# P times V in two runs instead of four, twelve buffers for P, the experts' matrices streamed in at the end

## The edit

P times V of an example is done in two runs, nine tiles in slot 8 and four in slot 12. P gets 12 buffers instead of 5, and V 22 places instead of 18. The experts' matrices lose their place in SBUF: each is loaded, once P times V of the last example has released its buffer, into one of eight of the buffers of P, by eight transfers of 512 KB on the queue of SyncE. The chunks behind the last example wait for the matrix that they use. The order of the slots, the slots in which the context is cut, and those of some put-off pieces of the tail (a list cut from the diff) are set anew. The last pair's product with the experts' matrices is done in halves of 256 columns instead of 512.

```diff
--- before.py
+++ after.py
@@ -27,8 +27,9 @@
 
 V_UNITS = [(0, 1), (2,), (3, 4), (5,), (6, 7), (8,), (9, 10), (11, 12)]
 V_USES = len(V_UNITS)
-V_RING = 18
-PROBS = 5
+V_RING = 22
+
+PROBS, LAST_AT = TILES - 1, (B - 1) * TILES
 SP = S + 1
 VW = D + 1
 PAIRS = H // 2
@@ -77,27 +78,27 @@
 
 
 SLOTS = [
-    [D0, k_(0, 0), D1, D2, T, k_(0, 1), S0, v_(0), S1],
-    [D0, D1, S0, D2, a_(0, 0), T, a_(0, 1), S1],
-    [D0, a_(0, 2), D1, S0, a_(0, 3), S1, a_(0, 4), D2, T],
-    [S0, D0, v_(1), a_(0, 5), S1, D1, D2, a_(0, 6), k_(1, 0), a_(0, 7), T],
-    [S0, D0, k_(1, 1), D1, S1, a_(1, 0), a_(1, 1), pv_(0), D2, a_(1, 2), a_(1, 3), T],
-    [NS, v_(2), a_(1, 4), S0, D0, v_(3), D1, D2, a_(1, 5), T, S1, a_(1, 6)],
-    [D0, S0, D1, D2, k_(2, 0), a_(1, 7), k_(2, 1), pv_(1), T, S1],
-    [D0, a_(2, 0), D1, a_(2, 1), v_(4), S0, S1, a_(2, 2), a_(2, 3), v_(5), a_(2, 4), D2, T],
-    [D0, S0, k_(3, 0), S1, a_(2, 5), a_(2, 6), D1, pv_(2), a_(2, 7), D2, T],
-    [D0, a_(3, 0), k_(3, 1), v_(6), a_(3, 1), D1, S0, D2, a_(3, 2), S1, a_(3, 3), T],
-    [D0, v_(7), a_(3, 4), S0, D1, a_(3, 5), S1, D2, a_(3, 6), a_(3, 7), T],
-    [D0, D1, D2, S0, S1, T, XT],
-    [D0, D1, S0, S1, Q, D2, T, M, pv_(3)],
+    [k_(0, 0), D0, D1, k_(0, 1), D2, T, S0, S1],
+    [S0, D0, D1, D2, v_(0), S1, a_(0, 0), a_(0, 1), T],
+    [D0, D1, S0, D2, a_(0, 2), a_(0, 3), S1, v_(1), a_(0, 4), a_(0, 5), T],
+    [D0, S0, a_(0, 6), D1, k_(1, 0), S1, D2, a_(0, 7), k_(1, 1), T],
+    [S0, D0, D1, a_(1, 0), D2, v_(2), a_(1, 1), S1, a_(1, 2), T],
+    [S0, a_(1, 3), a_(1, 4), D0, D1, D2, S1, T, a_(1, 5)],
+    [a_(1, 6), S0, v_(3), a_(1, 7), k_(2, 0), D0, k_(2, 1), S1, D1, a_(2, 0), D2, NS, T],
+    [v_(4), a_(2, 1), v_(5), a_(2, 2), D0, D1, S0, a_(2, 3), S1, D2, a_(2, 4), T, k_(3, 0)],
+    [S0, D0, S1, a_(2, 5), D1, k_(3, 1), a_(2, 6), D2, pv_(0), a_(2, 7), T],
+    [D0, a_(3, 0), a_(3, 1), S0, v_(6), S1, a_(3, 2), D1, a_(3, 3), D2, T],
+    [S0, a_(3, 4), S1, D0, D1, D2, a_(3, 5), T],
+    [S0, D0, v_(7), D1, D2, a_(3, 6), T, XT, S1],
+    [a_(3, 7), S0, D0, S1, Q, M, D1, pv_(1), D2, T],
 ]
 
 
-PV_TILES = [(0, 1, 2), (3, 4, 5), (6, 7, 8), (9, 10, 11, 12)]
-
-
-CUTS = {t: [] for t in range(TILES)} | {4: [(1, 2)], 6: [(1, 3), (2, 0)], 9: [(2, 1)]}
-RSTD_SLOT = 6
+PV_TILES = [(0, 1, 2, 3, 4, 5, 6, 7, 8), (9, 10, 11, 12)]
+
+
+CUTS = {t: [] for t in range(TILES)} | {4: [(1, 2)], 5: [(1, 3)], 7: [(2, 0)], 11: [(2, 1)]}
+RSTD_SLOT = 10
 
 
 
@@ -132,12 +133,12 @@
 FILL_AT = {n: [sum(list(FILL.values())[:i]) + j for j in range(FILL[n])] for i, n in enumerate(FILL)}
 SUMS_AT = dict(zip(("hidden", "down0", "down1", "down2"), range(QUADS)))
 
-T_SLOT = dict(zip(T_PE, [0, 1, 2, 3, 4, 5, 6, 7, 9, 10, 11, 12, 13, 14, 15, 17, 18]))
...
+T_SLOT = dict(zip(T_PE, [0, 1, 2, 3, 4, 5, 6, 7, 8, 10, 11, 12, 13, 14, 15, 17, 18]))
+
...
 
 T_DRAIN = {
     "o_turned": ("dve", "on"), "on_turned": ("act", "onT1"), "cross_out": ("dve", "x1"),
@@ -196,7 +197,6 @@
         sq, sk, sv, so = (sb(f"s{n}", [P, KC, C]) for n in "qkvo")
         w_router = sb("w_router", [P, KC, E])
         w_gate = sb("w_gate", [P, KC, HID])
-        w_down = sb("w_down", [P, KH, E * C])
 
         ctx_raw = sb("ctx_raw", [P, KC, GMAX])
         ctx_hi = [sb(f"ctx_hi{n}", [P, KC, GMAX], F32R) for n in range(2)]
@@ -283,7 +283,8 @@
         x2_out, x2_in = sem("x2_out"), sem("x2_in")
         row_ready = sem("row_ready")
         rows_cleared, rows_out = sem("rows_cleared"), sem("rows_out")
-        results_filled, down_in = sem("results_filled"), sem("down_in")
+        results_filled = sem("results_filled")
+        down_in = [sem(f"down_in{e}") for e in range(E)]
         rows_in = [sem(f"rows_in{n}") for n in range(4)]
         rows_turned, turned_copied, expert_done, result_made = (
             sem("rows_turned"), sem("turned_copied"), sem("expert_done"), sem("result_made"))
@@ -328,11 +329,14 @@
 
         in_rows = [t[:].rearrange("p k n -> p (k n)").bitcast(F32)[:, 0:ROW] for t in ctx_hi + ctx_lo]
         turned = [t[:].rearrange("p k n -> p (k n)")[:, 0:HID] for t in (wq, ctx_raw)]
-        made = [probs[QUADS][:, k * C:(k + 1) * C] for k in range(4)]
+        past = QUADS * 4 * C
+        made = [v_sb[:, past + k * C:past + (k + 1) * C] for k in range(3)]
+        made.append(ctx_raw[:].rearrange("p k n -> p (k n)")[:, HID:HID + C])
+        w_down = [probs[(LAST_AT + 1 + e) % PROBS][:].rearrange("p (k c) -> p k c", c=C) for e in range(E)]
         flat_pair = k_pair[:].rearrange("p k h s -> p (k h s)").bitcast(F32)
         got = [[t[:, q * 4 * C:(q + 1) * 4 * C].rearrange("p (n c) -> p n c", c=C) for q in range(QUADS)]
                for t in (flat_pair, v_sb[:])]
-        y = [probs[q][:].rearrange("p (n c) -> p n c", c=C) for q in range(QUADS)]
+        y = [probs[(LAST_AT + 1 + E + q) % PROBS][:].rearrange("p (n c) -> p n c", c=C) for q in range(QUADS)]
         def made_rows(n):
             return made[n % 4]
 
@@ -407,8 +411,10 @@
                 for n in range(part, CHUNKS + TOPK, 8):
                     sp.dma_start(rows_at[n * P:(n + 1) * P, :], row).then_inc(rows_cleared, 16)
 
-            def down_weights(part):
-                sp.dma_start(w_down[:, part, :], a["down"][part * P:(part + 1) * P, :]).then_inc(down_in, 16)
+            def down_weights(e):
+                sp.wait_ge(pv_done, LAST_AT + e + 2)
+                sp.dma_start(w_down[e], a["down"][:, e * C:(e + 1) * C].rearrange("(k p) c -> p k c", p=P)
+                             ).then_inc(down_in[e], 16)
 
 
             def fill_results(n):
@@ -431,8 +437,6 @@
                     load_ctx(sp, b + 1, 3)
                 if first:
                     late_weights(0)
-                if 4 <= b < 4 + KH:
-                    down_weights(b - 4)
                 if prep:
                     stack_k(sp, b + 1, 1, main)
                 if qprep:
@@ -505,6 +509,8 @@
                              .rearrange("(k p) s -> p k s", p=P)).then_inc(ctx_in, 16)
 
             def tail_only(p):
+                for e in range(E):
+                    down_weights(e)
                 sp.wait_ge(v_filled, B * V_USES)
                 sp.wait_ge(rows_out, 16 * TOPK * LAST)
                 for n in range(CHUNKS):
@@ -1307,8 +1313,9 @@
                 elif n.startswith("down"):
                     need("pool", "hid")
                     j = int(n[4])
-                    ins = full(down_ps[j % 2][:], lambda k: hidden[:, k, :],
-                               lambda k: w_down[:, k, j * 512:(j + 1) * 512], KH)
+                    for half in range(2):
+                        ins = full(down_ps[j % 2][:, half * C:(half + 1) * C], lambda k: hidden[:, k, :],
+                                   lambda k: w_down[2 * j + half][:, k], KH)
                 elif n == "hidden":
                     ins = full(x_ps[:], lambda k: xnT[:, k, :], lambda k: w_gate[:, k, :], KC)
                 ins.then_inc(t_pe, 1)
@@ -1367,13 +1374,13 @@
                 edge = P if first == last else last * CAPACITY - n * P
                 for lo, hi, e in ((0, edge, first), (edge, P, last)):
                     if lo < hi:
+                        if (n * P + lo) % CAPACITY == 0:
+                            pe.wait_ge(down_in[e], 16)
                         ins = full(expert_ps[n % 2][lo:hi, 0:C], lambda k: turned[n % 2][:, k * P + lo:k * P + hi],
-                                   lambda k: w_down[:, k, e * C:(e + 1) * C], KH)
+                                   lambda k: w_down[e][:, k], KH)
                 ins.then_inc(expert_done, 1)
 
             def tail_only(p):
-                pe.wait_ge(down_in, 16 * KH)
-
                 def chunk(n):
                     if n + 1 < CHUNKS:
                         turn(n + 1)
```

More of the change, by code:

```diff
@@ L133 @@
 SUMS_AT = dict(zip(("hidden", "down0", "down1", "down2"), range(QUADS)))
-T_SLOT = dict(zip(T_PE, [0, 1, 2, 3, 4, 5, 6, 7, 9, 10, 11, 12, 13, 14, 15, 17, 18]))
[L137 to L140, removed]
+T_SLOT = dict(zip(T_PE, [0, 1, 2, 3, 4, 5, 6, 7, 8, 10, 11, 12, 13, 14, 15, 17, 18]))
+PUT_OFF = {"xbo": ("o_turned", 1, 0), "xn2": ("cross_out", 1, 1), "p": ("s1", 1, 2), "ssum": ("p_turned0", 1,
+           2), "xn3": ("self_out", 1, 0), "gates": ("router", 1, 1), "sig0": ("hidden", 2, 2), "sig1":
+           ("hidden", 3, 0), "sig2": ("hidden", 3, 0), "sig3": ("hidden", 3, 2), "hid": ("hidden", 2, 0),
+           "scat0": ("hidden", 4, 1), "scat1": ("hidden", 5, 2)}
 T_DRAIN = {
```

## The program it belongs to

```python
x = x + xattn(layernorm(x), ctx, ctx)      # x (32, 64, 256), ctx (32, 1601, 256)
x = x + attn(layernorm(x))                 # causal, 64 rows
x = x + moe(layernorm(x))

def xattn(q, k, v):                        # b 32, h 16, d 16, t 64, s 1601
    qh, kh, vh = heads(q @ Wq.T + bq), heads(k @ Wk.T + bk), heads(v @ Wv.T + bv)
    p = softmax(einsum('bhtd,bhsd->bhts', qh, kh) * d ** -0.5)
    return merge(einsum('bhts,bhsd->bhtd', p, vh)) @ Wo.T + bo

def moe(x):                                # 2048 rows, 8 experts, top 2, capacity 320
    ...                                    # gates, places in the experts, weights of the two
    hidden = silu(x @ w_gate.T)            # (2048, 512)
    return sum(combine[:, e:e + 1] * (hidden @ w_down[e].T) for e in range(8))
```

## The kernel as it stood

| | |
|---|---|
| median of 3 runs | 1860.81 us (1859.67 to 1862.12) |
| the profiled execution's own time | 1866.71 us |
| its span in the trace | 1865.0 us |
| mean granted TensorE clock | 0.984 |
| busy: PE | 1782.7 us, 96% |
| busy: PEld (weight loads) | 1617.0 us, 87% |
| busy: DVE, ACT, POOL | 1098.0, 858.5, 691.4 us |
| the chain that ended last: PE | 86% of the span |
| P times V (o_ps, L1208): matmul instructions, busy | 13312, 215.4 us |
| idle of PEld just before P times V | 33.2 us, of it 29.4 us "issue" |

### Its profile

One profiled execution on the slowest core, in us unless ns is written; L12 is line 12 of the kernel. 1 busy time (PEld: TensorE's weight loads), 2 busy tenths in 40 slices (PEclk: granted clock), 3 DMA queues, 4 the chain that ended last, 5 costly groups with the idle time before them and its releaser, 6 DMA issues.

```text
span 1865.0 us, 57286 instructions
## 1 busy us (share of the span) xinstructions
PE 1782.7 (96%) x24284; PEld 1617.0 (87%) x24284; DVE 1098.0 (59%) x2413; ACT 858.5 (46%) x1615; POOL 691.4 (37%) x679
## 2 busy tenths in 40 slices
PE   6899999999999999999999999999999999999876
PEld 5889998989899898999989898998989898998754
DVE  4445665756557566656656665666656565664226
ACT  3445444545455454444544444554545444445310
POOL 4424344343434434343434334243433434341131
PEclk9999999999999999999999999999999999999888
DMA  6887565776557467675756565665646656573334
GB/s 150 213 209 182 145 155 140 178 181 167 141 144 178 122 172 171 153 182 142 179 125 164 128 164 145 158 154 142 159 116 159 162 137 168 130 169 90 119 98 141
DMA packets 203358, 285.84 MB, mean 153 GB/s; under 512 B 21472, under 2 KB 193376, under 8 KB 202592
## 3 DMA queue, kind: packets, MB, share of 16 engines
q1 hardware_dynamic: 191168, 263.50, 57.7%
q0 software_dynamic: 3360, 10.55, 1.6%
q10 hardware_dynamic: 8576, 8.13, 1.4%
HBM read 74.80 MB, written 24.62 MB: 53 GB/s over the span
## 4 chain that ended last, share of the span: by engine, by line
PE 86%; DVE 4%; issue 3%; SPq 2%; DMA 2%; POOL 1%; ACT 1%; POOLq 0%; DVEq 0%; ACTq 0%
PE yz_ps L1143 29%; PE s_ps L1192 11%; PE yz_ps L1175 10%; PE s_ps L1193 10%; PE o_ps L1208 9%; PE x_ps L1149 7%; PE yz_ps L1149 4%; PE x_ps L1275 2%; SPq L467 2%; PE x_ps L1293 2%; DVE k_lo L881 1%; PE x_ps L1250 1%; PE x_ps L1288 1%; DMA k_one<-k_hi 1%; DVE maxima L888 1%
## 5 line engine op out<-in xcount | busy, mean ns | idle before, releaser
L888 DVE TENSOR_REDUCE maxima<-yz_ps 128x1 f32<-128x384 f32 (+1 forms) x1024 | 557.1, 570 | 280.7 <-PE yz_ps L1175 265.2
L723 ACT ACTIVATE probs<-s_ps 128x512 f32<-128x512 f32 (+1 forms) x832 | 479.5, 597 | 209.7 <-PE s_ps L1193 193.4
L1192 PE MATMUL s_ps<-q_pair,k_pair 128*128 128x256 f32 (+1 forms) x1664 | 452.4, 296 | 0.2 <-issue 0.2
L1193 PE MATMUL s_ps<-q_max,k_one 65*128 65x256 f32 (+1 forms) x1664 | 432.5, 284 | 0.0
L605 POOL CAST ctx_hi<-ctx_raw 128x768 fp32r<-128x768 f32 (+1 forms) x128 | 109.1, 852 | 704.8 <-DMA ctx_raw<-in_ctx_t 473.9
L1175 PE MATMUL yz_ps<-k_hi,q_hi 128*128 128x384 f32 (+1 forms) x1024 | 336.8, 363 | 20.6 <-issue 8.9
L1192 PEld LDWEIGHTS s_ps<-q_pair,k_pair 128*128 128x128 f32 (+1 forms) x1664 | 312.0, 188 | 26.4 <-issue 21.4
L1193 PEld LDWEIGHTS s_ps<-q_max,k_one 65*128 65x128 f32 (+1 forms) x1664 | 312.1, 188 | 6.7 <-issue 3.6
L735 ACT ACTIVATE k_hi<-yz_ps,bk 128x384 fp32r<-128x384 f32 (+1 forms) x256 | 152.2, 595 | 280.7 <-PE yz_ps L1143 266.8
L881 DVE SCALAR_TENSOR_TENSOR k_lo<-yz_ps,bk,k_hi 128x384 fp32r<-128x384 f32 (+1 forms) x256 | 162.5, 635 | 190.7 <-ACT k_hi L735 184.6
L607 POOL TENSOR_TENSOR ctx_lo<-ctx_raw,ctx_hi 128x768 fp32r<-128x768 f32 (+1 forms) x128 | 245.4, 1917 | 10.3
(11 more groups left out here) (176 smaller groups left out, 2161.3 us busy)
## 6 DMA issues: line engine op xcount, KB each, us to landing
ctx_raw<-in_ctx_t SPq DMA_DIRECT2D x96, 384.0 KB, 4.7
k_pair<-k_hi SPq DMA_DIRECT2D x192, 192.0 KB, 3.6
k_pair<-k_lo SPq DMA_DIRECT2D x192, 192.0 KB, 4.0
k_one<-k_hi SPq DMA_DIRECT2D x192, 192.0 KB, 4.3
q_pair<-q_hi SPq DMA_DIRECT2D x128, 128.0 KB
ctx_raw<-in_ctx_t SPq DMA_DIRECT2D x32, 449.0 KB, 5.5
k_pair<-k_hi SPq DMA_DIRECT2D x64, 224.5 KB, 4.7
k_pair<-k_lo SPq DMA_DIRECT2D x64, 224.5 KB, 5.0
```

The lines of the kernel that those rows point to most:

```text
L723: s.activation(probs[n % PROBS][0:r, m * 512:(m + 1) * 512], s_ps[(2 * n + m) % 3][0:r, :], ACT.Exp).then_inc(probs_ready, 1)
L888: v.tensor_reduce(maxima[:, gr, j:j + 1], yz(b - 1, a_(gr, j))[:, 0:real_cols(gr)], AX.X, ALU.max).then_inc(a_reduced, 1)
L1192: mm(o, k_pair[:, m, hf, cols], q_pair[c][:, m, hf], start=True, stop=False)
L1193: ins = mm(o, k_one[:, m, hf, cols], q_max[c][:, m, hf], start=False, stop=True)
```

## Expected

The prediction took TensorE's own work to bound the main loop. From 1860.8 us it took 25 for fewer entries and added 5, giving 1841 us, between 1829 and 1854 eight times in ten.

## On the chip

Run time went up by 7.4%.

| | before | after |
|---|---|---|
| median | 1860.24 us (1859.09 to 1862.12, 4 runs) | 1997.24 us (1985.4 to 2001.98, 4 runs) |
| profiled execution: own time, span | 1866.71, 1865.0 us | 2001.98, 2000.2 us |
| mean granted TensorE clock | 0.984 | 0.967 |
| busy: PE | 1782.7 us, 96% | 1819.9 us, 91% |

After over before is 1.0739, with a 95% interval from 1.0685 to 1.0793: slower by 137 us.

The account below looks back on a forecast made before the run.

Parts of the forecast that it names:

- Only TensorE's own work counts: Main loop, 400 to 1060 us: TensorE busy 651.71 of 660 us, DVE, ACT and POOL at most 412 us.
- The gain, 25 us for 64 fewer entries into a run: P times V entered twice per example instead of four times; about 0.4 us per excursion, 25 us saved.
- The new order, up to 1 us over the whole loop: Main loop: the new order adds up to 1 us of waits for POOL and DVE.
- The range's slower side, 1 us more per example: TensorE waits each example for cut context or late DVE maxima: 32 us, with 8 at end 1876 us; slower: chance 0.10.
- The end, 4 to 6 us for loading the matrices late: After the last example: experts' 4.19 MB load late, rows land near 1752 instead of 1748.07, scatter delayed; 4 to 6 us lost.

## Afterwards

### Why the prediction was wrong

Forecast were 1841 us, faster by 20; measured were 1997.24, slower by 137. The main cause: with nine tiles of P times V in a row, TensorE runs through its instructions faster than they are fetched, and stops. Added up over the trace, the pauses inside the runs of P times V grew from 3.4 to 118.8 us.

**"Only TensorE's own work counts" in the loop.** It was argued from TensorE being busy for 651.71 of 660 us while the other engines had slack. What fails is the step behind it, that the matmuls stay as they are whatever stands beside them. One supplier was left out: the stream of instructions. P times V has the smallest pieces of the kernel. A weight load and its matmul together take 13.6 ns, so a block of 256 instructions lasts 1.8 us. The blocks come in DMA packets. By the medians over the 46 stops, the packet with the next block began 2.1 us after the block before it was entered, took 1.1 us, and work resumed 1.4 us after it: about 4.6 us from the entry into one block to the entry into the next. The mean pause was 2.6 us. Over the whole kernel a block is used up in about 10 us (193 in 2000), so the average told nothing of this. In three or four tiles there are at most 256 instructions: such a run seldom holds a whole block, and the slower instructions around it give the fetch its time. With nine there are 576. Of the 46 stops 44 lie in the runs of nine, and all 46 lie on one grid of 256 instructions over TensorE's whole program. Three changes to the kernel show the cause:

- With the data moves held back until the run was over, the same run of nine stopped for 58.7 us instead of 106.5, and the kernel took 1922.55 us instead of 1997.24. Both the fetch and its delay by traffic are in this: K's moves are released by the very tile ahead of the run. With almost no traffic, a block still took 3.4 us to follow the one before it, against 4.6.
- With four runs again, all else as changed, 5.0 us of stops were left and the time was 1893.14 us.
- With the long run in the old order of the slots the kernel took 2011.74 us; with four runs in that order, and the new buffers and late loads kept, 1865.56. The order isn't the cause.

The Trainium skill, on the page "Advanced Engine Details and Errata", section "ISA Cache", has the instructions come in lines of 16 KB, 256 instructions, of which only two are held. The trace agrees: 193 packets of 16,384 bytes, and stops 128 pairs apart. It agrees on the two as well: over the whole kernel, the packet with a block began 1.3 us (median) after the block before it was entered, and for nine blocks in ten between 1.1 us ahead of that entry and 3.4 us behind it, so that only one block was fetched ahead. The page "Runtime: NRT & Kernel Launch", section "Instruction fetch mechanics", has the engine fetch the next block while it executes the one at hand, and calls the fetch hidden because dispatch is slower. Here the measurement decides: for P times V dispatch is the faster one, 1.8 us for a block against 4.6 us for its arrival. The same section's 2,048 instructions held for TensorE don't fit either; with so many fetched ahead, a run of 576 would not stop.

**The gain, 25 us for 64 fewer entries into a run.** The pieces it was made from stand in the trace of the kernel before (0.18 us to enter and 0.23 us to leave a run), but they come from one run, and the whole was never measured by itself. It can at most have lessened the loss.

**The new order, up to 1 us over the whole loop.** This term was put near nothing without a reading. With four runs of P times V in both, and the same buffers and loads, the kernel took 1893.14 us in the new order and 1865.56 in the old: 27.6 us.

**The range's slower side, 1 us more per example.** This way to a slower kernel named the wrong supplier and too small a wait: a cut context, or maxima that DVE works off late. Measured: between the second and the last but one example, one took 57.82 us after and 53.63 before, 4.2 us more, 3.6 of it pauses. The waits for maxima did come, but in the kernel with four runs in the new order: 18.2 us, with 33 us lost against the kernel before.

**The clock.** It wasn't in the sum. The granted clock fell to 0.54 between 1017.63 and 1021.00 us, behind a pair of stops; behind a single stop of 3.15 us it stayed at 1.00 (1073.70 to 1078.00 us). The mean of 0.967 over 2000.2 us is 132 us at half clock, the 0.984 before are 60 us over 1865.0; half of the difference, 36 us, is an estimate of the lost work. With the data moves held back until the run of nine was over, the mean was 0.990.

**The end, 4 to 6 us for loading the matrices late.** This held in size where it was measured alone: with only the buffers and the late loads of the change (and the last product in halves) the kernel took 1865.56 us, 1.0028 of the time before. In the changed kernel itself, from the start of the last hidden matmul to the landing of the experts' rows it took 26.9 us, before 19.2, 7.7 us more, in one execution of each.

The sum with what was measured: 1865.0 us of span, less 25 for the entries, 115 of pauses, 36 of clock and 5 at the end give 1996 us; the span was 2000.2. That it comes out this close is in part luck: the 25 are unmeasured, and the 27.6 us of the new order are in no term. The same sum for the kernel with the moves held back (68 us of pauses, 11 less for the clock) gives 1902 us, and its span was 1919.9. The stops are the largest term in both.

What stays open: what the entries are worth alone, and how much of the new order's 27.6 us is left beside a run of nine. In the old order with the long run, a wait for the low part of K of 43.3 us, before 8.8, came beside 71.3 us of stops; its cause is open too.

### What to carry to other kernels

Before making one run of small matmuls out of several, count its instructions, weight loads included, and set the time of 256 of them against the time between the fetch of one block and the next in the trace (here 1.8 us against 3.4 with no traffic and 4.6 beside it); an average busy share of 99%, as before the change, says nothing on it. Keep such runs below a block, or put slow instructions between them, and don't let them start right behind the instruction that releases a burst of transfers. Read a pause whose cause is "issue" by its distance in instructions from the next one: 128 pairs of weight load and matmul give the fetch away.

### What the runs showed of the hardware

- TensorE's instructions travel through the DMA engines in packets of 16,384 bytes, and share them with data. At the 46 stops a packet took 0.9 to 1.6 us; work resumed 1.3 to 1.7 us after its end, at 45 of 46.
- Only one block was fetched ahead: over the whole kernel its packet began 1.3 us (median) after the block before it was entered.
- With the DMA engines 96% busy in the 1.99 us of work and 47% in the pause behind it, one block took 4.6 us from its entry to that of the next (1011.98 to 1016.54). With the moves held back, one with the same 1.99 us of work took 3.75 us (1081.12 to 1084.87), and the median over the 42 stops without traffic was 3.4 us.
- Stops of 1.65 and 2.57 us with 1.99 us of work between them were followed by a mean granted clock of 0.54 between 1017.63 and 1021.00 us, so that two stops this close cost more than their own length. Behind a single stop of 3.15 us the clock stayed at 1.00.
